# A recommender kernel's last block and its tower: dense features in the operand of layer 2's sums, the last layer with its vector stationary, the first layer in two parts

## The chip, the cores and the metric

The kernel runs on one core of a Trainium2 chip. The metric is the device time of one execution in microseconds (us): 603.23 us is the median of three executions of the kernel before, from 603.14 to 605.74. One more execution was recorded by the hardware profiler; its span, from the first to the last instruction, is 602.8 us, and its own device time is 604.58 us.

## The reference

512 samples. For each, 32 embedding rows of 32 numbers are gathered; three layers of feature crossing (a "CIN") follow, and a tower of three dense layers. The sizes are 128 outputs for layers 0 and 1 of the crossing, one for layer 2.

```python
e = stack([tbl_f[ids[:, f]] for f in range(32)], axis=1)      # 512 x 32 x 32
# crossing, layer by layer; h starts as e
z = relu(einsum('bhd,bmd,ohm->bod', h, e, W) + b)             # 128, 128, 1 outputs
# layers 0 and 1: first half goes on as h, second half is output; layer 2: all
z = sum(concatenate(outputs), axis=-1)                        # 64 + 64 + 1 numbers
h = concatenate([z, dense_ctx], axis=1)                       # 129 + 16 = 145
h = maximum(h @ W_top1 + b_top1, 0)                           # 145 -> 512
h = maximum(h @ W_top2 + b_top2, 0)                           # 512 -> 256
y = h @ W_top3                                                # 256 -> 1
```

## The kernel before

The samples are taken in 16 chunks of 32 samples (1024 columns, 32 samples by 32 numbers), four chunks to a group. Each engine has a program of its own, written out by hand, and semaphores tie them together; on each engine the order of the code is the order of execution. VectorE (DVE) forms products of features, ScalarE (ACT) copies sums out of PSUM with bias and ReLU and rounds products to the fp32r type, TensorE (PE) multiplies them with the weights. A plain fp32 matmul is two records in the profile, an fp32r matmul one. GpSimd gathers embedding rows, SyncE issues the stores and loads that spread them over the partitions.

`stages` runs one stage per chunk: layer 1 of this chunk, mixed with layer 0 of the next. In each of a stage's four steps PE runs `matmuls` (L809, eight records) and then `matmuls_parts` (L818). For each pair of chunks `layer2_q` (L885) multiplies layer 1's output by layer 2's weights, DVE multiplies the result with the features (`layer2`, L765), and `layer2_sum` (L896) adds over partitions; ACT's `copy_z2` (L531) and DVE's `sum_z2` (L770) leave `z2sum`, one number per sample, in which each of the rows of partitions 0 to 3, 32 to 35, 64 to 67 and 96 to 99 stands for other samples. `spread_z2` (L779) multiplies `z2sum` with a mask into `feat_z2`, 128 partitions by 512 samples, where each sample's number stands on one partition and zero on the rest. `wt1z` holds the one weight row of that number on all partitions, so that a matmul adds it to the tower's first layer.

The tower runs on two sets of samples: 0 to 447 (n = 0) and the last 64 (n = 1). Its first layer is four blocks of 128 outputs (`tower1(n, i)`), each of three matmuls into one bank: `feat` with `wt1a` (L903, the 128 sums of layers 0 and 1), `dense` with `wt1d` (L906, 16 partitions, the dense features) and `feat_z2` with `wt1z` (L910). The second layer is two blocks of four matmuls each (`tower2`, L957). In the third (`tower3`, L967) the hidden values of 128 samples are the stationary operand and the vector `wt3` of one column streams, once for each of the two halves of the 256 hidden values; the results lie down the partitions. ACT copies the outputs of the first two layers (L538) and the result (L600), and SyncE stores it (L458).

The tower of the first 448 samples stands inside the last stage: two blocks ahead of `matmuls` in step 1, two in step 2. What follows the last stage: three matmuls of `tower2(0, 0)`, `layer2_q` (it waits for ACT's copy h1 at L523), the fourth of `tower2(0, 0)` and one of `tower2(0, 1)`, `layer2_sum`, the other three of `tower2(0, 1)`, the four blocks of `tower1(1, i)`, `tower3(0)`, `tower2(1, 0)` and `tower2(1, 1)`, and `tower3(1)`.

At the start ACT issues 20 loads of weights and constants (L464), and PE and DVE wait for all of them; before any product the embedding rows have to be gathered, stored and loaded again.

Of the kernel before, what the change touches and what calls it, by code (L numbers as in the profile page):

```python
# [60 lines left out]
def build(nc, table, ids, dense_t, w0a, w0b, w16, w1, w2, bias_cin, b2, wt1a, wt1z, wt1d, bt1,  # L61
# [5 lines left out]
    with ExitStack() as ctx:  # L67
# [42 lines left out]
        dense = sb("dense", [NDENSE, B])  # L110
# [3 lines left out]
        y_sb = sb("y_sb", [P, NT])  # L114
# [28 lines left out]
        mask = sb("mask", [P, KC * 4])  # L143
# [111 lines left out]
        def bank2(i):  # L255
            return z1_ps[:, i, :]
# [97 lines left out]
        def _(sp):  # L354
# [102 lines left out]
            sp.wait_ge(s_ye, 1)  # L457
            sp.dma_start(y_out.rearrange("(p t) o -> p (t o)", t=NT), y_sb[:]).then_inc(s_out, 16)  # L458
# [3 lines left out]
        def _(act):  # L462
            for dst, src in loads:
                act.dma_start(dst, src).then_inc(s_w, 16)  # L464
# [79 lines left out]
            def copy_tower2(n, i):  # L544
                copy_tower(n, i, bank2(i), hid2, U2, bt2_sb, s_m2, s_m2e)
# [40 lines left out]
            nc.scalar.activation(y_sb[:, 0:1], bias_sb[:, 0:1], ACT.Relu).then_inc(s_table, 1)  # L586
# [7 lines left out]
            copy_tower2(0, 1)  # L594
            for i in range(U1 // P):
                copy_tower1(1, i)
            for i in range(U2 // P):
# [4 lines left out]
        @block.vector
        def _(dve):

            dve.wait_ge(s_ids, 16)
# [197 lines left out]
        def _(pe):  # L803
# [247 lines left out]
```

## Time and profile before

| | |
|---|---|
| device time, median of three | 603.23 us (603.14 to 605.74) |
| profiled execution: device time | 604.58 us |
| profiled execution: span | 602.8 us |
| PE busy | 573.5 us, 95% |
| DVE busy | 523.3 us, 87% |
| ACT busy | 280.1 us, 46% |
| the last stage's last matmul of L818 gives way to the tower | at 581.48 us |
| result copied (L600) | from 600.70 us, 0.17 us |

The page gives busy time by engine, a strip of 40 slices, and the chain of work that ended last. The trace can be asked for a stretch of one engine in order of time, for busy time and granted TensorE clock by stretches, and for the DMA queues. A matmul's busy time includes the way of its last column through the array and overlaps with the next, so what a matmul costs on PE is read as the distance from its start to the next one's start.

### The profile page before, as it was taken

How to read it: one execution, taken by the hardware profiler on the slowest of the kernel's cores; microseconds unless marked ns; L12 is line 12 of the kernel's file. 1: busy time of each engine (PE TensorE's matmuls, PEld its weight loads, DVE VectorE, ACT ScalarE, POOL GpSimd, SP SyncE). 2: the span in 40 equal slices, each digit the busy share in tenths (PEclk: the TensorE clock that was granted, in tenths of full speed). 3: DMA queues.
4: the chain of work that ended last, by engine and by line, in shares of the span. 5: the costliest groups of instructions: out<-in, count | busy, mean ns of one | idle time of the engine just before them, and what ended most of it. 6: DMA issues, size and time to landing. Idle time of an engine off the chain costs nothing.

```text
span 602.8 us, 5946 instructions
## 1 busy us (share of the span) xinstructions
PE 573.5 (95%) x1784; PEld 308.7 (51%) x1784; DVE 523.3 (87%) x302; ACT 280.1 (46%) x244; POOL 231.3 (38%) x135
## 2 busy tenths in 40 slices
PE   0669999999999999999999999999999999999998
PEld 0224555555554645555555546455555546455457
DVE  0439999999999999999999999999999899999520
ACT  0052656363737264462737263653627372733321
POOL 5775888867867363462807172000000000000000
PEclk9969999999999999999999999999999999999996
DMA  7785836555372817365564718274645627021000
GB/s 223 206 265 184 285 110 224 170 207 182 127 264 69 275 53 246 138 224 162 186 200 127 259 40 270 81 237 138 217 161 180 199 83 270 5 85 55 1 0 0
DMA packets 32672, 96.60 MB, mean 160 GB/s; under 512 B 9521, under 2 KB 19441, under 8 KB 28689
## 3 DMA queue, kind: packets, MB, share of 16 engines
q1 hardware_dynamic: 24624, 89.22, 44.4%
q10 hardware_dynamic: 3936, 5.10, 2.8%
q0 software_dynamic: 4096, 2.11, 2.2%
q8 instruction: 7, 0.11, 0.1%
q14 instruction: 9, 0.07, 0.0%
HBM read 91.15 MB, written 5.24 MB: 160 GB/s over the span
## 4 chain that ended last, share of the span: by engine, by line
PE 88%; DVE 3%; issue 3%; ACT 2%; DMA 2%; ACTq 1%; POOL 0%; SPq 0%; DVEq 0%
PE z_ps L809 49%; PE z_ps L818 31%; DVE prod L638 1%; PE z_ps L859 1%; PE z_ps L957 1%; PE z0b_ps L809 1%; ACT hid L492 1%; PE z_ps L848 1%; PE q_ps L885 1%; ACTq L314 1%; DVE raw L722 1%; DMA gathered<-in_table,rows_sb 1%; PE z0b_ps L967 1%; DMA xs_lo<-x_fields_first 1%; POOL gathered L333 0%
## 5 line engine op out<-in xcount | busy, mean ns | idle before, releaser
L809 PE MATMUL z_ps<-prod,w_sb 128*128 128x512 f32 x736 | 331.7, 597 | 6.1 <-DVE prod L638 5.8
L333 POOL DMA_INDIRECT gathered<-in_table,rows_now x96 | 192.9, 2009 | 104.1 <-DMA x_fields<-gathered 75.2
L809 PEld LDWEIGHTS z_ps<-prod,w_sb 128*128 128x128 f32 x736 | 139.1, 191 | 156.6 <-issue 146.4
L478 ACT ACTIVATE part_hi<-raw 128x512 fp32r<-128x512 f32 (+1 forms) x64 | 101.9, 1592 | 74.7 <-DVE raw L722 74.2
L745 DVE TENSOR_TENSOR part_lo<-raw,part_hi 128x512 fp32r<-128x512 f32 (+1 forms) x64 | 120.8, 1887 | 13.0 <-ACT part_hi L478 12.5
L492 ACT ACTIVATE hid<-z_ps,bias_sb 32x1024 f32<-32x1024 f32 (+1 forms) x90 | 99.6, 1107 | 58.7 <-PE z_ps L848 43.0
L818 PE MATMUL z_ps<-part_hi,w_hi 128*128 128x512 f32 x208 | 88.5, 501 | 0.0
L638 DVE TENSOR_TENSOR prod<-hid,xs_lo 128x2048 f32<-128x2048 f32 x32 | 73.1, 2285 | 4.1 <-ACT hid L492 4.1
L722 DVE TENSOR_TENSOR raw<-hid,xs_lo 128x2048 f32<-128x2048 f32 x32 | 73.1, 2284 | 2.1 <-ACT hid L492 2.1
L722 DVE TENSOR_TENSOR raw<-hid,xs_hi 128x2048 f32<-128x2048 f32 x32 | 73.2, 2287 | 0.0
L638 DVE TENSOR_TENSOR prod<-hid,xs_hi 128x2048 f32<-128x2048 f32 x32 | 73.1, 2284 | 0.0
L638 DVE TENSOR_TENSOR prod<-x,xs_lo 128x2048 f32<-128x2048 f32 x30 | 67.9, 2286 | 1.7 <-PE z_ps L809 1.7
L818 PE MATMUL z_ps<-part_lo,w_hi 128*128 128x512 f32 x208 | 66.2, 394 | 0.0
L818 PE MATMUL z_ps<-part_hi,w_lo 128*128 128x512 f32 x208 | 66.1, 393 | 0.0
L517 ACT ACTIVATE direct<-z_ps,bias_sb 64x1024 f32<-64x1024 f32 x16 | 17.7, 1108 | 92.3 <-PE z_ps L818 92.3
L818 PEld LDWEIGHTS z_ps<-part_hi,w_hi 128*128 128x128 f32 x208 | 38.5, 189 | 30.0 <-issue 26.0
L818 PEld LDWEIGHTS z_ps<-part_lo,w_hi 128*128 128x128 f32 x208 | 39.1, 188 | 11.9 <-issue 3.8
L818 PE MATMUL z_ps<-raw,w_odd 128*128 128x512 f32 x96 | 43.8, 593 | 0.0
L818 PEld LDWEIGHTS z_ps<-part_hi,w_lo 128*128 128x128 f32 x208 | 39.1, 188 | 8.9
L333 POOL DMA_INDIRECT gathered<-in_table,rows_sb x32 | 35.5, 1111 | 13.0 <-issue 8.8
L818 PEld LDWEIGHTS z_ps<-raw,w_odd 128*128 128x128 f32 x96 | 18.3, 191 | 22.9 <-issue 22.9
L752 DVE TENSOR_REDUCE feat<-direct 128x1024 f32 (+1 forms) x16 | 19.4, 1212 | 8.8 <-ACT direct L517 8.8
(74 smaller groups left out, 221.1 us busy)
## 6 DMA issues: line engine op xcount, KB each, us to landing
xs_hi<-x_fields SPq DMA_DIRECT2D x60, 512.0 KB, 5.9
xs_lo<-x_fields SPq DMA_DIRECT2D x56, 512.0 KB, 6.1
x<-x_fields SPq DMA_DIRECT2D x60, 128.0 KB
x<-x_fields SPq DMA_DIRECT2D x30, 256.0 KB, 7.2
x_fields<-gathered SPq DMA_DIRECT2D x30, 128.0 KB, 6.0
xs_hi<-x_fields_first SPq DMA_DIRECT2D x8, 256.0 KB, 5.6
xs_lo<-x_fields SPq DMA_DIRECT2D x8, 256.0 KB, 4.6
xq<-x_fields SPq DMA_DIRECT2D x60, 32.0 KB, 5.4
```

The lines of the kernel that those rows point to most:

```text
L314: eng.dma_start(to[q:P:G4, :, HC * h:HC * h + HC], bass.AP(row.tensor, row.offset, [[HC, F], [HC, tiles], [1, HC]])).then_inc(loaded, 16)
L333: pool.indirect_dma_start(out=gathered[:, k, i, :], out_offset=None, in_=table, in_offset=bass.IndirectOffsetOnAxis(ap=rows[:, i:i + 1], a ...
L478: nc.scalar.activation(flat(part_hi, i % SRING, i), flat(raw, i % RAWS, i), ACT.Copy).then_inc(s_part_hi, 1)
L492: return nc.scalar.activation(out, z[lo:lo + n, :], ACT.Relu, bias=bias_sb[lo:lo + n, 0:1])
L517: nc.scalar.activation(direct[0:H, r % 2, :], z[0:H, :], ACT.Relu, bias=bias_sb[0:H, 1:2]).then_inc(s_direct, 1)
L638: dve.tensor_tensor(prod[:, to, :, :], x0.unsqueeze(1).broadcast_to([P, 2, C]), x1, ALU.mult).then_inc(s_prod, 1)
L722: dve.tensor_tensor(raw[:, i % RAWS, :, :], hid[:, s, 1, :].unsqueeze(1).broadcast_to([P, 2, C]), xs, ALU.mult).then_inc(s_raw, 1)
L745: dve.tensor_tensor(flat(part_lo, i % SRING, i), flat(raw, i % RAWS, i), flat(part_hi, i % SRING, i), ALU.subtract).then_inc(s_part_lo, 1)
L752: dve.tensor_reduce(feat[:, bass.ts(c, NB)], direct[:, r % 2, :].rearrange("p (b d) -> p b d", d=D), AX.X, ALU.add).then_inc(s_dsum, 1)
L809: last = pe.matmul(out[:, half, :], weights[j], prod[:, at, j, HC * half:HC * half + HC], start=start and j == 0, stop=stop and j == 1)
L818: return pe.matmul(z1_banks(g, r)[:, half, :], w, p[:, at, j, HC * half:HC * half + HC], start=False, stop=ends)
L848: last = pe.matmul(z0_banks(g, r)[:, j, :], w16_parts[:, j, :], parts16[:], start=False, stop=True)
```

## The change

It touches the tower, the sums that feed it, and the store of the result; the loops over the chunks stay as they are, with other line numbers.

- The dense features no longer have a tile and a matmul of their own. They are loaded into partitions 4 to 19 of `feat_z2`, which the sums of layer 2 leave free, and their weights stand in the same rows of `wt1z`. So L906 is gone, 8 matmuls. `feat_z2` is zeroed whole at the very start by DVE, and the load of the dense features, now the last of 19, waits for that. `spread_z2` writes only the rows that carry sums, four partitions at a time, in 4 + 2 small instructions instead of 2 + 1, all behind `sum_z2`.
- In the last layer the vector `wt3` is stationary (one column) and the hidden values stream: 448 columns for n = 0 and 64 for n = 1, two matmuls each. The results lie along one partition, DVE copies 448 of them and ACT 64, and the store reads one partition. The samples are taken in their natural order.
- For the last 64 samples the first layer is split: `tower1_feat` runs ahead, beside `layer2_sum`, and `tower1_rest`, which needs the sums of layer 2, before the last three matmuls of `tower2(0, 1)`. `tower3(0)` moves behind `tower2(1, 0)` and `tower2(1, 1)`, which write to banks of their own.

```diff
-        dense = sb("dense", [NDENSE, B])
-        y_sb = sb("y_sb", [P, NT])
+        y_sb = sb("y_sb", [1, B])
...
-                 (ones[:], ones_in), (mask[:], mask_in), (dense[:], dense_t),
-                 (wt1a_sb[:], wt1a), (wt1z_sb[:], wt1z), (wt1d_sb[:], wt1d), (bt1_sb[:], bt1), (wt2_sb[:], wt2),
-                 (bt2_sb[:], bt2), (wt3_sb[:], wt3)]
+                 (ones[:], ones_in), (mask[:], mask_in),
+                 (wt1a_sb[:], wt1a), (wt1z_sb[:], wt1z), (bt1_sb[:], bt1), (wt2_sb[:], wt2),
+                 (bt2_sb[:], bt2), (wt3_sb[:], wt3), (feat_z2[4:4 + NDENSE, :], dense_t)]
...
-        def bank2(i):
-            return z1_ps[:, i, :]
+        def bank2(n, i):
+            return q_ps[:, 0, :] if n and i == 0 else s_ps if n else z1_ps[:, i, :]
+
+        def bank3(n):
+            return z0_ps[:, n, :]
...
-            sp.wait_ge(s_ye, 1)
-            sp.dma_start(y_out.rearrange("(p t) o -> p (t o)", t=NT), y_sb[:]).then_inc(s_out, 16)
+            sp.wait_ge(s_ye, 2)
+            sp.dma_start(y_out.rearrange("b o -> o b"), y_sb[:]).then_inc(s_out, 16)
...
             for dst, src in loads:
+                if src is dense_t:
+
+                    act.wait_ge(s_zero, 1)
...
-            copy_tower2(0, 1)
             for i in range(U1 // P):
                 copy_tower1(1, i)
+            copy_tower2(0, 1)
...
-            act.wait_ge(s_y, 1)
-            nc.scalar.activation(y_sb[:], s_ps[:, 0:NT], ACT.Copy).then_inc(s_ye, 1)
+            act.wait_ge(s_y, 2)
+            lo, hi = TB[1]
+            nc.scalar.activation(y_sb[:, lo:hi], bank3(1)[0:1, lo:hi], ACT.Copy).then_inc(s_ye, 1)
...
+            dve.memset(feat_z2[:], 0.0).then_inc(s_zero, 1)
             dve.wait_ge(s_ids, 16)
...
-            dve.memset(feat_z2[:, KC * NB * (NG - 1):B], 0.0).then_inc(s_zero, 1)
...
-                    spread_z2(0, P, 0, NG - 1, 0, KC)
-                    dve.wait_ge(s_spread, 1)
-                    spread_z2(0, H, NG - 1, NG, 0, 2)
+                    for k in range(KC):
+                        spread_z2(NG, k, 0, NG if k < 2 else NG - 1)
...
+            def spread_z2(ready, k, g0, g1):
+
+                dve.wait_ge(s_z2s, ready)
+                rows = slice(F * k, F * k + 4)
+                shape = [4, g1 - g0, 4, NBQ]
+                to = feat_z2[rows, KC * NB * g0:KC * NB * g1].rearrange("p (g k j b) -> p g k j b", k=KC, j=4, b=NBQ)
+                dve.tensor_tensor(to[:, :, k, :, :], z2sum[rows, g0:g1, :].unsqueeze(2).broadcast_to(shape),
+                                  mask[rows, :].unsqueeze(1).unsqueeze(3).broadcast_to(shape),
                                   ALU.mult).then_inc(s_spread, 1)
...
-            spread_z2(H, P, NG - 1, NG, 2, KC)
+            for k in range(2, KC):
+                spread_z2(NG + 1, k, NG - 1, NG)
+            dve.wait_ge(s_y, 1)
+            lo, hi = TB[0]
+            dve.tensor_copy(y_sb[:, lo:hi], bank3(0)[0:1, lo:hi]).then_inc(s_ye, 1)
...
-            def tower1(n, i):
+            def tower1_feat(n, i):
...
-                pe.matmul(bank1(n, i)[:, lo:hi], wt1d_sb[:, P * i:P * i + P], dense[:, lo:hi],
-                          start=False, stop=False)
-
-                pe.wait_ge(s_spread, n + 2)
+            def tower1_rest(n, i):
+
+                lo, hi = TB[n]
+                pe.wait_ge(s_spread, KC + 2 * n)
                 pe.matmul(bank1(n, i)[:, lo:hi], wt1z_sb[:, P * i:P * i + P], feat_z2[:, lo:hi],
                           start=False, stop=True).then_inc(s_m1, 1)
...
             def tower3(n):
...
-                for t in range(TB[n][0] // P, TB[n][1] // P):
-                    for k in range(U2 // P):
-                        last = pe.matmul(s_ps[:, t:t + 1], hid2[:, k, P * t:P * t + P], wt3_sb[:, k:k + 1],
-                                         start=(k == 0), stop=(k == U2 // P - 1))
-                return last
+                for k in range(U2 // P):
+                    last = pe.matmul(bank3(n)[0:1, lo:hi], wt3_sb[:, k:k + 1], hid2[:, k, lo:hi],
+                                     start=(k == 0), stop=(k == U2 // P - 1))
+                last.then_inc(s_y, 1)
...
+    wt1z = np.zeros((KC, F, U1), np.float32)
+    wt1z[:, :4, :] = wt1[O]
+    wt1z[0, 4:4 + NDENSE, :] = wt1[O + 1:]
```

How the work stands in a row on PE shows at three places. First, PE in the last stage, behind step 0 (x4 is four matmuls, and 128x448 what one writes). Before:

```order
L818 MATMUL z0_ps<-part_hi,w1_lo 128x512
L903 MATMUL z1_ps<-feat,wt1a_sb 128x448
L906 MATMUL z1_ps<-dense,wt1d_sb 128x448
L910 MATMUL z1_ps<-feat_z2,wt1z_sb 128x448
L903 MATMUL z1_ps<-feat,wt1a_sb 128x448
L906 MATMUL z1_ps<-dense,wt1d_sb 128x448
L910 MATMUL z1_ps<-feat_z2,wt1z_sb 128x448
L809 MATMUL z0_ps<-prod,w1_sb 128x512 x4
```

The same place now:

```order
L826 MATMUL z0_ps<-part_hi,w1_lo 128x512
L911 MATMUL z1_ps<-feat,wt1a_sb 128x448
L918 MATMUL z1_ps<-feat_z2,wt1z_sb 128x448
L911 MATMUL z1_ps<-feat,wt1a_sb 128x448
L918 MATMUL z1_ps<-feat_z2,wt1z_sb 128x448
L817 MATMUL z0_ps<-prod,w1_sb 128x512 x4
```

The matmul of 16 partitions between the two of 128 is gone; the same holds a step later for the other two blocks.

Second, PE right behind the last stage (`x4` with `wt2_sb` is the tower's second layer, `h1` with `w2_sb` layer 2 of the crossing). Before:

```order
L957 MATMUL z1_ps<-x4,wt2_sb 128x448 x3
L885 MATMUL q_ps<-h1,w2_sb 32x256 x8
L957 MATMUL z1_ps<-x4,wt2_sb 128x448 x2
L896 MATMUL z0b_ps<-qprod,ones 32x256 x2
L957 MATMUL z1_ps<-x4,wt2_sb 128x448 x3
L903 MATMUL q_ps<-feat,wt1a_sb 128x64
L906 MATMUL q_ps<-dense,wt1d_sb 128x64
L910 MATMUL q_ps<-feat_z2,wt1z_sb 128x64
```

The same place now:

```order
L966 MATMUL z1_ps<-x4,wt2_sb 128x448 x3
L893 MATMUL q_ps<-h1,w2_sb 32x256 x8
L966 MATMUL z1_ps<-x4,wt2_sb 128x448
L911 MATMUL z0_ps<-feat,wt1a_sb 128x64 x2
L904 MATMUL z0b_ps<-qprod,ones 32x256 x2
L911 MATMUL q_ps<-feat,wt1a_sb 128x64
L911 MATMUL z0b_ps<-feat,wt1a_sb 128x64
L966 MATMUL z1_ps<-x4,wt2_sb 128x448
L918 MATMUL q_ps<-feat_z2,wt1z_sb 128x64
L918 MATMUL z0b_ps<-feat_z2,wt1z_sb 128x64
L918 MATMUL z0_ps<-feat_z2,wt1z_sb 128x64 x2
```

The four matmuls with `feat` now stand on both sides of `layer2_sum`, and the four with `feat_z2` follow with one 448-column matmul between, where three stood before.

Third, PE at the program's end. Before:

```order
L903 MATMUL z0_ps<-feat,wt1a_sb 128x64
L906 MATMUL z0_ps<-dense,wt1d_sb 128x64
L910 MATMUL z0_ps<-feat_z2,wt1z_sb 128x64
L967 MATMUL z0b_ps<-wt3_sb,hid 128x1 x6
L957 MATMUL z1_ps<-x4,wt2_sb 128x64 x8
L967 MATMUL z0b_ps<-wt3_sb,hid 128x1 x2
```

The same place now:

```order
L966 MATMUL z1_ps<-x4,wt2_sb 128x448 x3
L966 MATMUL q_ps<-x4,wt2_sb 128x64 x4
L966 MATMUL z0b_ps<-x4,wt2_sb 128x64 x4
L976 MATMUL z0_ps<-hid,wt3_sb 1x448 x2
L976 MATMUL z0_ps<-hid,wt3_sb 1x64 x2
```

Six matmuls of one streamed column have become two of 448, and they stand between the second layer of the last samples and the last two matmuls.

## Rows read from the trace of the kernel before

**Rows 1.** From the page: busy time by engine.

```profile
PE 573.5 (95%) x1784; PEld 308.7 (51%) x1784; DVE 523.3 (87%) x302; ACT 280.1 (46%) x244; POOL 231.3 (38%) x135
```

**Rows 2.** Timeline of PE, last stage: start us, duration us, engine, line, operands, count.

```profile
552.28 0.92 PE L903 MATMUL z_ps<-feat,wt1a_sb 128*128 128x448 f32 x2
553.13 1.01 PE L906 MATMUL z_ps<-dense,wt1d_sb 16*128 16x448 f32 x2
554.07 1.02 PE L910 MATMUL z_ps<-feat_z,wt1z_sb 128*128 128x448 f32 x2
554.93 0.92 PE L903 MATMUL z_ps<-feat,wt1a_sb 128*128 128x448 f32 x2
```

**Rows 3.** Timeline of PE's weight loads (PEld) there; in brackets the idle time before.

```profile
553.12 0.29 PEld L906 LDWEIGHTS z_ps<-dense,wt1d_sb 16*128 16x128 f32 x2 [0.65 <-issue]
554.55 0.19 PEld L903 LDWEIGHTS z_ps<-feat,wt1a_sb 128*128 128x128 f32 x1 [0.19 <-issue]
```

**Rows 4.** Timeline of DVE in the last stage.

```profile
549.41 0.79 DVE L779 TENSOR_TENSOR feat_z<-z2sum,mask 128x384 f32<-128x384 f32 x2
550.13 1.20 DVE L752 TENSOR_REDUCE feat<-direct 128x32 f32<-128x1024 f32 x1
560.24 2.29 DVE L745 TENSOR_TENSOR part_lo<-raw,part_hi 128x2048 fp32r<-128x2048 f32 x1 [2.30 <-ACT part_hi L478]
```

**Rows 5.** Timeline of PE behind the last stage, to the last matmul.

```profile
581.48 2.42 PE L957 MATMUL z_ps<-x,wt_sb 128*128 128x448 f32 x6
584.07 0.67 PE L885 MATMUL q_ps<-h,w_sb 64*32 64x256 f32 x16 [0.17 <-ACT h L523]
584.67 1.77 PE L957 MATMUL z_ps<-x,wt_sb 128*128 128x448 f32 x4
586.37 0.63 PE L896 MATMUL z0b_ps<-qprod,ones 128*32 128x256 f32 x4
586.92 2.52 PE L957 MATMUL z_ps<-x,wt_sb 128*128 128x448 f32 x6
589.28 0.33 PE L903 MATMUL q_ps<-feat,wt1a_sb 128*128 128x64 f32 x2
593.06 2.67 PE L967 MATMUL z0b_ps<-wt_sb,hid 128*128 128x1 f32 x12
595.59 3.65 PE L957 MATMUL z_ps<-x,wt_sb 128*128 128x64 f32 x16
599.65 1.01 PE L967 MATMUL z0b_ps<-wt_sb,hid 128*128 128x1 f32 x4 [0.40 <-ACT hid L538]
```

**Rows 6.** Timeline of ACT and DVE behind the last stage.

```profile
584.83 0.69 DVE L765 TENSOR_TENSOR qprod<-q_ps,xq 128x512 f32<-128x512 f32 x1 [0.79 <-PE q_ps L885]
587.04 0.47 ACT L531 ACTIVATE z<-z0b_ps,b_sb 64x256 f32<-64x256 f32 x1 [0.68 <-PE z0b_ps L896]
587.54 0.42 DVE L770 TENSOR_REDUCE z2sum<-z 64x8 f32<-64x256 f32 x1 [2.02 <-ACT z L531]
587.99 0.22 DVE L779 TENSOR_TENSOR feat_z<-z2sum,mask 64x64 f32<-64x64 f32 x1
600.70 0.17 ACT L600 ACTIVATE y_sb<-z0b_ps 128x4 f32<-128x4 f32 x1 [1.10 <-PE z0b_ps L967]
```

**Rows 7.** Weight loads of 64-column matmuls at either clock, from the timeline.

```profile
590.85 0.30 PEld L910 LDWEIGHTS z0b_ps<-feat_z,wt1z_sb 128*128 128x128 f32 x2
595.52 3.53 PEld L957 LDWEIGHTS z_ps<-x,wt_sb 128*128 128x128 f32 x16
```

**Rows 8.** Stretches: length, PE, PEld, DVE, ACT, POOL busy, granted clock (PEclk), DMA share, GB/s.

```profile
592.00:593.00 1.00, 1.00 (x8) 0.86 (x8) 0.00 (x0) 0.31 (x1) 0.00 (x0) 0.98 0.00 0
593.00:594.00 1.00, 1.00 (x7) 1.00 (x6) 0.00 (x0) 0.31 (x1) 0.00 (x0) 0.50 0.00 0
```

**Rows 9.** DMA: the store of the result, KB and us to landing; GpSimd's queue, packets, MB, share.

```profile
out_y<-y_sb SPq DMA_DIRECT2D x1, 2.0 KB, 1.5
q0 software_dynamic: 4096, 2.11, 2.2%
```

More of the change, by code:

```diff
@@ L142, in build @@
         ones = sb("ones", [P, F])
-        mask = sb("mask", [P, KC * 4])
+        mask = sb("mask", [P, 4])
         z0_ps = ps("z0_ps", [P, 2, HC])
@@ L544, in copy_tower2 @@
             def copy_tower2(n, i):
-                copy_tower(n, i, bank2(i), hid2, U2, bt2_sb, s_m2, s_m2e)
+                copy_tower(n, i, bank2(n, i), hid2, U2, bt2_sb, s_m2, s_m2e)
             def stage(g, r):
@@ L584, in _ @@
             act.wait_ge(s_w, 16 * NLOADS)
-            nc.scalar.activation(y_sb[:, 0:1], bias_sb[:, 0:1], ACT.Relu).then_inc(s_table, 1)
+            nc.scalar.activation(y_sb[:, 0:1], bias_sb[0:1, 0:1], ACT.Relu).then_inc(s_table, 1)
             round_16(0, 0)
@@ L930, in stage @@
                         pe.wait_ge(s_z1e, c)
-                        tower1(0, 2 * i - 2)
-                        tower1(0, 2 * i - 1)
+                        for k in (2 * i - 2, 2 * i - 1):
+                            tower1_feat(0, k)
+                            tower1_rest(0, k)
                     matmuls(pairs1(g, r, i), ring1(g, r, i), z1_banks(g, r),
@@ L956, in tower2 @@
                         pe.wait_ge(s_m1e, U1 // P * n + k + 1)
-                    last = pe.matmul(bank2(i)[:, lo:hi], wt2_sb[:, k, P * i:P * i + P], hid1[:, k, lo:hi],
+                    last = pe.matmul(bank2(n, i)[:, lo:hi], wt2_sb[:, k, P * i:P * i + P], hid1[:, k, lo:hi],
                                      start=(k == 0), stop=(k == U1 // P - 1))
@@ L974, in _ @@
             tower2(0, 0, range(3, 4))
+            for i in range(2):
+                tower1_feat(1, i + 2)
+            layer2_sum((KC // 2) * NG, NG, range(2, KC))
+            for i in range(2):
+                tower1_feat(1, i)
             tower2(0, 1, range(0, 1))
-            layer2_sum((KC // 2) * NG, NG, range(2, KC))
+            for i in range(U1 // P):
+                tower1_rest(1, i)
             tower2(0, 1, range(1, 4))
-            for i in range(U1 // P):
-                tower1(1, i)
             pe.wait_ge(s_z2, NG + 1)
-            tower3(0)
             for i in range(U2 // P):
                 tower2(1, i)
-            tower3(1).then_inc(s_y, 1)
+            tower3(0)
+            tower3(1)
 def kernel(**inputs):
@@ L1010 @@
     wt1 = a["W_top1"]
-    ids = a["ids"].reshape(P, NT, F).transpose(1, 0, 2).reshape(NCH, 4, NBQ, F)
+    wt1z = np.zeros((KC, F, U1), np.float32)
+    wt1z[:, :4, :] = wt1[O]
+    wt1z[0, 4:4 + NDENSE, :] = wt1[O + 1:]
+    wt1z = wt1z.reshape(P, U1)
+    ids = a["ids"].reshape(NCH, 4, NBQ, F).copy()
     ids[0] = ids[0].reshape(2, 4, NBQ // 2, F).transpose(1, 0, 2, 3).reshape(4, NBQ, F)
```

18 lines of the change are left out of this document (5 added, 13 removed).

## The prediction, made before the changed kernel was run

> **What bounds the kernel now.** I read the busy times first: PE is busy for 573.5 of the 602.8 us, DVE for 523.3 [rows 1]. The change leaves the loops alone, so the question is what PE's row costs in two places: the last stage, where the tower of the first 448 samples stands between `matmuls` and `matmuls_parts`, and the 21 us behind it. So next came PE's timeline there, from start to start. In the last stage PE goes from matmul to matmul without a wait, and DVE waits for others, 2.30 us once, for ACT [rows 4]: PE is the bound. Behind it PE waits only 0.17 us for h1 and 0.40 us for ACT's last copy [rows 5]. So the chain of work that ended last lies on PE here, with ACT's copies as short links.
>
> The third view is the weight loads and the fourth the granted clock, because two of the prices hang on them. A block's three matmuls start at 552.28, 553.13 and 554.07, and the next block at 554.93 [rows 2]: 2.65 us a block. L906 with its 16 partitions takes 0.94 us, more than the 0.85 of L903 with 128. Its loads begin only when the matmul itself does, at 553.12, while the load for the L903 after L910 begins at 554.55, 0.38 us ahead of its matmul [rows 3]. So a change of shape between two matmuls exposes a load of about 0.1 us, both on the way in and on the way out. The clock is at 2.4 GHz (1.00) until 592.98 and at 1.2 GHz (0.50) from then on [rows 8]; from 589.28 PE had done nothing but 64-column matmuls, without a gap [rows 5].
>
> **The last stage: -4.6 us.** Six records of 448 columns take 586.92 to 589.28, 2.36 us with one exposed load [rows 5]; without the load of 0.11 that is 0.375 each. A block is now L911 and L918, four records of one shape: 1.50 us. Four blocks save 4 x (2.65 - 1.50) = 4.6 us. If L918's loads stayed exposed (it has a wait ahead of it), the block would be 0.85 + 0.86 = 1.71 [rows 2] and the saving 3.8; that is the lower end. What could eat it: DVE must have the operands ready. The spreads took 0.72 us from start to start (549.41 to 550.13) and the feature sums end at 551.33, 0.95 us ahead of L903 at 552.28 [rows 2, 4]. The new spreads are four, each of at most 128 elements a partition, so each lies near the 0.22 us of 64 elements [rows 6] and below the 0.57 left for the 384-element one; I take 0.25, in all 1.0, and 0.1 for the wait for `sum_z2` now ahead of the first. The sums end at 551.7, still in time. Later, `part_lo` and `part_hi` of steps 2 and 3 hang on the same tower blocks through ACT, so they move earlier with PE; the one at 560.24 had waited for ACT, which had waited for a tower block [rows 4]. So the 4.6 arrives whole.
>
> **The tail, step by step.** Count from 581.48, the first L957; before, the result is copied at 600.87, which is 19.4. Now:
>
> - Up to the end of `layer2_q` nothing moves (584.67, 3.2). One 448-column matmul with its exposed load: 0.85, to 4.0.
> - A 64-column matmul has loads longer than its passes. At 2.4 GHz two loads take 0.30 together and one 0.19, so they follow each other by 0.11; at 1.2 GHz sixteen take 3.53, 0.22 each [rows 7]. At full clock such a matmul costs 0.22, at half 0.44. Two of them: to 4.5.
> - `layer2_sum`, 586.37 to 586.92, 0.55: to 5.0; ACT can read it 0.67 after its start, at 5.15 [rows 5, 6]. Two 64-column matmuls with an exposed load, 0.55: to 5.6; one of 448 columns: to 6.3.
> - Meanwhile ACT, then the sum on DVE (0.50 and 0.45 from start to start) bring the spreads to 6.1 and two spreads of at most 0.22 each to 6.55 [rows 6]. PE waits for 0.3. Four 64-column matmuls: to 7.5. Here a small wait is new; behind it only the tower is queued.
> - Three of 448 columns, 2.25: to 9.75. `tower2(1)`, sixteen records of 0.11: to 11.5. ACT has copied the first layer's 64 columns long before, and its two copies of the second layer are covered by `tower3(0)`: that takes away the 0.40.
> - `tower3(0)`: four records of 448 columns, 1.5 and 0.1 for the shape: to 13.1. `tower3(1)`: four of 64 columns with one-column loads, between 0.05 and 0.11 each, 0.3: to 13.4.
> - DVE reads 448 columns on one partition from 13.25 on. No row has this; nearest are the 0.69 us of 512 columns from PSUM [rows 6] and below them the 0.22 of 64. I take 0.6: 13.85. ACT's copy, 0.17 before, ends at the same moment. Before, four columns did it in 0.17, so this part costs.
>
> The store then goes as before, 1.5 us to landing [rows 9], from one partition instead of 128; I take no difference, bounds -0.3 and +0.5. The tail thus saves 19.4 - 13.9 = 5.5 us. Where it comes from: 0.107 on each of 32 records that ran at half clock, 3.4 us, and 2.1 us from removed loads, the removed L906 and the wait.
>
> The swap itself is no gain of work. `tower3(0)` was twelve loads, at full clock 12 x 0.11 = 1.3 us, and is now 1.5. The Trainium skill ("TensorE: Matmul & The Clock Gate", LDWEIGHTS) says that a weight load's time goes by its columns, 128 / 1.2 ns, and that a matmul takes as long as the columns that it streams, however few it fills: by that rule streaming 448 columns into one output speaks against this change, by 0.2 us, as the rows have it too.
>
> The start: one ACT issue fewer and 32 KB less load. PE and DVE wait for the loads, but the first products wait for the gathered rows, so I take 0, bounds -0.3 and +0.3. DVE's memset at the very start stands where it waited for the indices.
>
> **The sum.** 4.6 + 5.5 = 10.1 us: 604.58 - 10.1 = 594.5 by the profiled execution, 603.23 - 10.1 = 593.1 by the median, which is 1.35 lower. What differs between the executions is not shown; the moment at which the clock falls may. In an execution of the old kernel where it falls 1.6 us later, half of that, 0.8, is saved already, and the change brings less. I forecast **594.0**, the middle of the two.
>
> **Rivals.**
>
> *The clock falls earlier.* The new tail has a stretch of mixed small matmuls from 4.0 to 7.5. If they already bring the clock to half, and it stays there, `tower2(1)` costs 3.5 instead of 1.75, `tower3(0)` 3.0 instead of 1.5 and the rest 0.3: 3.5 us lost, 597.5. For it: the old tail fell with PE busy all the time. Against: it took 3.7 us of nothing but 64 columns, and here 448-column matmuls stand between; the longest pure run is 1.75. The Trainium skill (same page, its part on oscillation) names gaps without matmuls as what gates the clock. Here the row shows no gap before the fall, so the measurement decides; by the page alone the clock would stay up. Chance 0.16.
>
> *Loads stay exposed.* The waits between the two halves of a block, or other shapes than I think, keep each load in the open: 0.8 in the last stage, and 0.1 on each of 16 small matmuls in the tail: 2.4 lost, 596.4. Against: L903 has a wait ahead of it as well and is loaded ahead [rows 3]. Chance 0.09.
>
> *It doesn't do what it says.* The spreads come too late for L911, or the split tower gives its gain back in the wait for the spreads. The cover is 0.95 us in the one place; to lose the gain the six spreads would need over 1 us each. At that, 601. Chance 0.02.
>
> *Slower: the store in pieces.* The result now leaves one partition. If it goes out as 512 pieces of four bytes behind each other on one queue, each costs about what a piece of GpSimd's gathers does: 2.2% of 16 x 602.8 us over 4096 packets is 52 ns. 512 of them are 26.6 us: 594 + 25 = 619. It decides from 200 pieces in a row on (10.1 / 0.052). Against: source and destination are both contiguous, and the old store was 128 pieces in 1.5 us. Chance 0.02.
>
> **How the numbers follow.** The forecast has 0.71. Its own range goes from 592.2 (the median's 593.1, with store, start and DVE's copy 0.3 better each) to 596. The rivals at 596.4 and 597.5 belong inside, so that no more than 2 in 10 are left out: **592.2 to 597.8**. A measurement can tell about 0.5%, 3 us, from no change. Faster than 600.2: 0.71 + 0.16 + 0.09 = 0.96; within 0.5%: 0.02; slower: 0.02.
>
> **What would show it.** In the profile after: no L906, the four blocks at 1.50 us each (1.71: exposed loads); the feature sums on DVE still before L911; 64-column matmuls at 0.22 us or 0.44; the wait of PE before the first L918 of 64 columns at 0.3; the clock at 1.00 until `tower3(1)`; DVE's copy near 0.6; landing of the store near 1.5. The forecast is wrong if the clock falls before the last eight L966, or if the result's copy lies more than 14.5 us behind the first L966.

## The result, and the profile after

The changed kernel took 596.36 us (median of four executions, 595.5 to 597.25), the kernel before 604.11 (four executions, 603.14 to 605.74). The ratio is 0.987 with a 95% interval of 0.985 to 0.990: 7.75 us faster. The forecast was 594.0 with a range of 592.2 to 597.8. The direction and the range were right; the size was 2.4 us too large (10.1 forecast). The kernel before spreads more than the changed one: over 31 executions it took 601.62 to 605.74 us with a median of 603.51, over eight the changed kernel took 595.32 to 597.25. So the gain is known to about 1 us. The profiled execution after took 597.25 us with a span of 595.1, 7.7 less than the 602.8 of before, so these two traces can be laid beside each other.

Busy time by engine on the page, as in [rows 1]:

```profile
PE 566.0 (95%) x1760; PEld 301.7 (51%) x1760; DVE 524.7 (88%) x306; ACT 279.3 (47%) x244; POOL 235.4 (40%) x135
```

PE has lost 7.5 us of busy time and stays the bound. PE in the last stage, timeline, as in [rows 2]:

```profile
554.77 0.92 PE L911 MATMUL z_ps<-feat,wt1a_sb 128*128 128x448 f32 x2
555.52 0.91 PE L918 MATMUL z_ps<-feat_z,wt1z_sb 128*128 128x448 f32 x2
556.27 0.92 PE L911 MATMUL z_ps<-feat,wt1a_sb 128*128 128x448 f32 x2
557.02 0.92 PE L918 MATMUL z_ps<-feat_z,wt1z_sb 128*128 128x448 f32 x2
```

A block goes from 554.77 to 556.27, 1.50 us, with no exposed load between its halves. But it starts at 554.77, where the old one started at 552.28 [rows 2]: 2.49 us were lost on the way there, in loops that the change does not touch.

DVE's spreads in the last stage and the sums behind them, as in [rows 4]:

```profile
551.89 1.16 DVE L784 TENSOR_TENSOR feat_z<-z2sum,mask 4x128 f32<-4x128 f32 x4
553.08 1.22 DVE L756 TENSOR_REDUCE feat<-direct 128x32 f32<-128x1024 f32 x1
```

The four take 1.19 us from start to start, 0.30 each, and the sums end at 554.30, 0.47 ahead of L911: hidden, with half of the old cover left. PE behind the last stage, as in [rows 5]:

```profile
579.50 2.42 PE L966 MATMUL z_ps<-x,wt_sb 128*128 128x448 f32 x6
582.09 0.67 PE L893 MATMUL q_ps<-h,w_sb 64*32 64x256 f32 x16 [0.17 <-ACT h L527]
582.68 1.02 PE L966 MATMUL z_ps<-x,wt_sb 128*128 128x448 f32 x2
583.54 0.55 PE L911 MATMUL z_ps<-feat,wt1a_sb 128*128 128x64 f32 x4
584.02 0.62 PE L904 MATMUL z0b_ps<-qprod,ones 128*32 128x256 f32 x4
585.07 0.97 PE L966 MATMUL z_ps<-x,wt_sb 128*128 128x448 f32 x2
586.11 0.43 PE L918 MATMUL q_ps<-feat_z,wt1z_sb 128*128 128x64 f32 x2
587.05 2.47 PE L966 MATMUL z_ps<-x,wt_sb 128*128 128x448 f32 x6
589.36 1.00 PE L966 MATMUL q_ps<-x,wt_sb 128*128 128x64 f32 x8
591.18 1.89 PE L976 MATMUL z_ps<-hid,wt_sb 128*1 128x448 f32 x8
```

ACT, DVE and SyncE at the end, and two stretches with the granted clock (PEclk is the fourth value from the right, before the DMA share), as in [rows 6] and [rows 8]:

```profile
592.88 0.61 DVE L808 COPY y_sb<-z_ps 1x448 f32<-1x448 f32 x1 [6.83 <-PE z_ps L976]
593.11 0.21 ACT L605 ACTIVATE y_sb<-z_ps 1x64 f32<-1x64 f32 x1 [1.50 <-PE z_ps L976]
593.52 0.31 SPq L459 DMA_DIRECT2D out_y<-y_sb  x1
590.00:592.00 2.00, 2.00 (x15) 1.35 (x14) 0.00 (x0) 0.82 (x3) 0.00 (x0) 1.00 0.00 0
592.00:594.00 2.00, 1.07 (x7) 0.30 (x5) 0.61 (x1) 0.21 (x1) 0.00 (x0) 1.00 0.00 0
```

(L808 is DVE's copy, L605 ACT's, L459 SyncE's store.) The clock is at 1.00 up to the end of the work; in the kernel before it was at 0.50 from 592.98 on [rows 8]. The sixteen 64-column records from 589.36 on take 1.82 us, the old ones took 4.06 up to the start of the third layer, with a wait in it [rows 5].

So the 7.7 us split, by these two traces:

| stretch | before | after | difference | forecast |
|---|---|---|---|---|
| start and loops, up to the tower's first matmul | 552.28 | 554.77 | +2.49 | 0 |
| last stage, from there to the second layer | 29.20 | 24.73 | -4.47 | -4.6 |
| tail, to the end of the result's copy | 19.39 | 13.99 | -5.40 | -5.5 |
| from there to the end of the span | 1.93 | 1.61 | -0.32 | 0 |

The two terms that the prediction worked out came as forecast. The first row is what it had put at nothing.

### The profile page after: what moved, and what is told of

It reads as the page before. It is cut to its first block, busy times and chain, and to the rows that moved or that the text cites. A ratio compares the mean times of both kernels' runs of the same rounds, so it can differ in the third digit from the quotient of the medians.

```text
span 595.1 us, 5900 instructions
## 1 busy us (share of the span) xinstructions
PE 566.0 (95%) x1760; PEld 301.7 (51%) x1760; DVE 524.7 (88%) x306; ACT 279.3 (47%) x244; POOL 235.4 (40%) x135
## 4 chain that ended last, share of the span: by engine, by line
PE 87%; DMA 3%; DVE 3%; ACT 2%; issue 2%; SPq 1%; POOL 0%; DVEq 0%; ACTq 0%
PE z_ps L817 49%; PE z_ps L826 31%; DVE prod L643 1%; PE z0b_ps L817 1%; ACT hid L496 1%; DMA x_fields_first<-gathered 1%; DMA gathered<-in_table,rows_sb 1%; DMA xs_lo<-x_fields_first 1%; PE z_ps L856 1%; PE q_ps L893 1%; DVE raw L727 1%; SPq L309 1%; PE z_ps L966 1%; POOL gathered L334 0%; PE z0b_ps L904 0%
## 5 line engine op out<-in xcount | busy, mean ns | idle before, releaser
L817 PE MATMUL z_ps<-prod,w_sb 128*128 128x512 f32 x736 | 331.0, 596 | 6.8 <-DVE prod L643 6.5
L826 PE MATMUL z_ps<-part_hi,w_hi 128*128 128x512 f32 x208 | 89.1, 503 | 0.0
L826 PE MATMUL z_ps<-part_lo,w_hi 128*128 128x512 f32 x208 | 66.8, 396 | 0.0
L826 PE MATMUL z_ps<-part_hi,w_lo 128*128 128x512 f32 x208 | 66.5, 394 | 0.0
L826 PEld LDWEIGHTS z_ps<-part_hi,w_hi 128*128 128x128 f32 x208 | 38.4, 189 | 30.3 <-issue 26.1
L826 PEld LDWEIGHTS z_ps<-part_lo,w_hi 128*128 128x128 f32 x208 | 39.1, 188 | 12.6 <-issue 3.8
L826 PEld LDWEIGHTS z_ps<-part_hi,w_lo 128*128 128x128 f32 x208 | 39.0, 188 | 9.6
L826 PE MATMUL z_ps<-raw,w_odd 128*128 128x512 f32 x96 | 43.8, 592 | 0.0
L334 POOL DMA_INDIRECT gathered<-in_table,rows_sb x32 | 38.4, 1201 | 13.0 <-issue 9.4
L826 PEld LDWEIGHTS z_ps<-raw,w_odd 128*128 128x128 f32 x96 | 18.2, 190 | 23.0 <-issue 22.7
```

The source lines that it names most:

```text
L334: pool.indirect_dma_start(out=gathered[:, k, i, :], out_offset=None, in_=table, in_offset=bass.IndirectOffsetOnAxis(ap=rows[:, i:i + 1], a ...
L817: last = pe.matmul(out[:, half, :], weights[j], prod[:, at, j, HC * half:HC * half + HC], start=start and j == 0, stop=stop and j == 1)
L826: return pe.matmul(z1_banks(g, r)[:, half, :], w, p[:, at, j, HC * half:HC * half + HC], start=False, stop=ends)
```

## The experiments

Of the first row's 2.49 us, 0.69 lie before 41 us, at DVE's first product with `hid`, layer 1's input. Before, then after:

```profile
40.00 2.34 DVE L638 TENSOR_TENSOR prod<-hid,xs_lo 128x2048 f32<-128x2048 f32 x1 [4.05 <-ACT hid L492]
40.69 2.29 DVE L643 TENSOR_TENSOR prod<-hid,xs_lo 128x2048 f32<-128x2048 f32 x1 [3.16 <-ACT hid L496]
```

From this product to the tower's first matmul, the stretch called "the loops" from here on, it is 512.28 us before and 514.08 after, 1.80 more. PE's groups show where: the fp32r matmuls of L818, now L826. Before, then after (busy us and mean ns of one behind the bar):

```profile
L818 PE MATMUL z_ps<-part_hi,w_hi 128*128 128x512 f32 x208 | 88.5, 501 | 0.0
L818 PE MATMUL z_ps<-part_lo,w_hi 128*128 128x512 f32 x208 | 66.2, 394 | 0.0
L818 PE MATMUL z_ps<-part_hi,w_lo 128*128 128x512 f32 x208 | 66.1, 393 | 0.0
```

```profile
L826 PE MATMUL z_ps<-part_hi,w_hi 128*128 128x512 f32 x208 | 89.1, 503 | 0.0
L826 PE MATMUL z_ps<-part_lo,w_hi 128*128 128x512 f32 x208 | 66.8, 396 | 0.0
L826 PE MATMUL z_ps<-part_hi,w_lo 128*128 128x512 f32 x208 | 66.5, 394 | 0.0
```

Together that is 1.6 us more for the same 624 matmuls. Nothing about them was changed but the place of their weights in SBUF, the memory that the engines read: with `dense` gone (2048 bytes of each partition) and `y_sb` grown from 32 allotted bytes to 2048, every tile from `w0_sb` to `w1_lo` stands 32 bytes lower. `w1_hi` went from byte 209376, 32 behind a multiple of 64, to 209344, a multiple of 64. That became the first theory; the rival was that the two traces simply differ as executions do. The first four kernels were run beside each other and beside the kernel before.

**e1_again.** No edit.

> The changed kernel once more. Two traces so far: behind the start it stands 0.69 us later than the one before, and drifts by 1.7 us more over the loops, 231 to 234 ns between fp32r matmuls where 228 to 231 stood before. Theory A (both belong to this kernel): they come back, the fourth gather lands 5.5 us after its issue, the tower starts 2 us or more later than 552.3, time near 596. Rival (they belong to one execution): the drift is gone, or the gather lands near 4.1 us, time near 594.

596.44 us (595.32 to 596.89), the kernel before 602.69 over seven executions beside it: 6.25 us less, where the first comparison had 7.75. In its trace the tower starts at 552.80. The fp32r matmuls are again 231 to 234 ns apart and the loops take 514.09 us, so the drift belongs to the kernel. The start does not: DVE's product with `hid` stands at 38.70 this time, two us earlier than in the first trace, with the same code, and the fourth gather landed 4.52 us after its issue, between theory and rival. So half of theory A fell: the 0.69 us at the start can be an execution's and need not be the change's.

**e2_pad32.**

```diff
+        pad = sb("pad", [P, 8])
         w0_sb = sb("w0_sb", [P, SLO, O])
```

> The changed kernel with an unused tile of 32 bytes per partition ahead of the weights, so that the fp32r weights of layer 1 stand at the same distance from a 64-byte boundary as before the change, which had moved them by 32 bytes. Theory A (the drift comes from where the weights stand): fp32r matmuls again 228 to 231 ns apart, and 1.7 us less than the changed kernel in the same call. Rival (it does not): 231 to 234 ns and the same time within 0.4 us.

594.30 us (593.63 to 594.51), 2.1 less than e1_again and 8.4 less than the kernel before beside it. The loops take 512.24 us again. PE's groups:

```profile
L827 PE MATMUL z_ps<-part_hi,w_hi 128*128 128x512 f32 x208 | 88.4, 500 | 0.0
L827 PE MATMUL z_ps<-part_lo,w_hi 128*128 128x512 f32 x208 | 66.2, 393 | 0.0
L827 PE MATMUL z_ps<-part_hi,w_lo 128*128 128x512 f32 x208 | 66.0, 393 | 0.0
```

They are back at what they took before the change. 32 unused bytes give 2.1 us.

**e3_late_loads.**

```diff
-                 (wt1a_sb[:], wt1a), (wt1z_sb[:], wt1z), (bt1_sb[:], bt1), (wt2_sb[:], wt2),
-                 (bt2_sb[:], bt2), (wt3_sb[:], wt3), (feat_z2[4:4 + NDENSE, :], dense_t)]
+                 (bt1_sb[:], bt1), (bt2_sb[:], bt2), (wt3_sb[:], wt3)]
+        late = [(wt1a_sb[:], wt1a), (wt1z_sb[:], wt1z), (wt2_sb[:], wt2), (feat_z2[4:4 + NDENSE, :], dense_t)]
...
                 copy_z1(g, r)
+                if isinstance(g, int) and KC * g + r == 1:
+                    act.wait_ge(s_zero, 1)
+                    for dst, src in late:
+                        act.dma_start(dst, src).then_inc(s_late, 16)
```

PE waits for these four ahead of the tower's first matmul (these lines are left out here). The weights stand as in the changed kernel.

> The changed kernel, but the four loads that only the tower needs (wt1a, wt1z, wt2, dense features; 1.06 MB of 2.6) are issued after the second chunk's stage. Theory (the gathers' landing is late because of these loads): the fourth gather lands in 3.5 us or less, the first store is issued before 12 us, and the time falls by 1.5 to 3 us. Rival (the start is bound by the gathers and their stores themselves): first store at 13.5 as now, time within 0.5 us of the changed kernel.

595.16 us (594.70 to 595.36), 1.3 less than e1_again, just under the 1.5 to 3 us that were expected. But the step by which it was to come did not show: the fourth gather landed after 3.83 us, not 3.5 or less, the first store was issued at 12.28 us, not before 12, and in other kernels with the loads unmoved it was issued anywhere from 11.95 to 13.55. DVE's product with `hid` stands at 38.65, and the loops take 514.12 us as in e1_again, so the gain lies in the start. It is small and its mechanism open.

**e4_merge_only.** The kernel before with `dense` moved into `feat_z2`, the spreads and the loads as changed, and nothing else. Its weights `w1_hi` stand 32 bytes behind a multiple of 64, as before.

> The kernel before with the first part of the change alone: dense features in feat_z2, small spreads; third layer, order and store as before. Theory: the last stage's four blocks at 1.50 us each, 4.6 us less there; in the tail the eight 64-column matmuls of the last first layer at 0.22 us each at full clock, 3.8 down to 2.0, so 1.8 less, and the clock then falls later; 4.6 + 1.8 = 6.4 us, up to 1.5 given back by the later start: 598 against 603.2 to 604. Rival (the last stage's gain is not on the chain): under 3 us in all.

597.41 us (594.48 to 597.67). The loops take 512.28 us, as before. Last stage from 552.07 to 576.67, 24.60: 4.6 us saved, as worked out. Its tail, and the stretch in which its clock falls:

```profile
584.47 0.33 PE L903 MATMUL q_ps<-feat,wt1a_sb 128*128 128x64 f32 x2
584.64 0.39 PE L908 MATMUL q_ps<-feat_z,wt1z_sb 128*128 128x64 f32 x2
586.20 1.45 PE L965 MATMUL z0b_ps<-wt_sb,hid 128*128 128x1 f32 x12
587.51 3.05 PE L955 MATMUL z_ps<-x,wt_sb 128*128 128x64 f32 x16
590.96 1.01 PE L965 MATMUL z0b_ps<-wt_sb,hid 128*128 128x1 f32 x4 [0.40 <-ACT hid L538]
588.00:590.00 2.00, 2.00 (x13) 2.00 (x12) 0.00 (x0) 0.31 (x1) 0.00 (x0) 0.55 0.00 0
```

The eight 64-column matmuls take 1.73 us (584.47 to 586.20) where twelve took 3.78 [rows 5], the twelve third-layer loads 1.31, as forecast at full clock. The clock still falls, at 588.2 in this trace. One of the four executions took 594.48 with a mean granted clock of 0.991 where the other three had 0.984 or 0.985 and 597.2 or more. That fits a clock that fell later in it, or not at all, but it has no trace, and the store is another candidate for a part of the 3 us: its landing took 3.0 us in this trace and 1.5 in that of the kernel before. The merge alone brings more than half of the gain: 5.3 us of the 8.4 of e2_pad32, whose weights also stand off the multiples of 64.

Then the rest of the change was taken apart, each kernel with the weights where the 32 bytes put them, so against 594.30. e5_late_pad, e6_old_tower3 and e7_old_order_pad ran at another time than e2_pad32, beside executions of the kernel before with a median of 604.40; their loops agree with those of e2_pad32 within 0.1 us (512.23, 512.30 and 512.29).

**e5_late_pad.** e2_pad32 and e3_late_loads in one.

> Both remedies in one: the 32 unused bytes ahead of the weights (alone 594.3) and the tower's loads behind the second chunk's stage (alone 595.2, against 596.4 of the changed kernel). Theory (two causes of their own, 2.1 and 1.3 us): 593.0, fp32r matmuls 228 to 231 ns apart. Rival (the late loads only had luck at the start): 594.3.

593.38 us (592.85 to 593.69), 0.982 of the kernel before with an interval of 0.979 to 0.985: the fastest kernel of this study, 3.0 us below the changed one. The 0.9 between it and e2_pad32 is in the direction of e3, less than its 1.3. DVE's product with `hid` stands at 38.61: the two kernels with late loads have the two earliest of thirteen traces.

**e6_old_tower3.** The third layer's swap undone, and with it the copy and the store of the result and the order of the samples; the rest kept, with an unused tile that holds the weights in place. Its main part:

```diff
-                for k in range(U2 // P):
-                    last = pe.matmul(bank3(n)[0:1, lo:hi], wt3_sb[:, k:k + 1], hid2[:, k, lo:hi],
-                                     start=(k == 0), stop=(k == U2 // P - 1))
+                for t in range(TB[n][0] // P, TB[n][1] // P):
+                    for k in range(U2 // P):
+                        last = pe.matmul(bank3(0)[:, t:t + 1], hid2[:, k, P * t:P * t + P], wt3_sb[:, k:k + 1],
+                                         start=(k == 0), stop=(k == U2 // P - 1))
```

> The changed kernel with the last layer as before (hidden values stationary, one column streamed, result down the partitions, ACT's copy of four columns, store from 128 partitions), but in its new place, and with the weights where they stood before, so it is to be compared with the 594.3 of e2_pad32. Theory of the prediction (the swap is no gain of work: 12 loads at 0.11 = 1.3 us against 1.5 + 0.1, and DVE's copy of 0.6 goes): the same as e2_pad32 or up to 0.5 us faster, as long as the clock stays up. Rival (the swap is what brings the tail's gain, through shorter work or by keeping the clock): 1 to 3 us slower, the clock at half before the end.

595.51 us (595.37 to 596.21), 1.2 slower than e2_pad32, so neither theory. The trace separates it:

```profile
588.97 1.90 PE L974 MATMUL z_ps<-wt_sb,hid 128*128 128x1 f32 x16
590.91 0.17 ACT L605 ACTIVATE y_sb<-z_ps 128x4 f32<-128x4 f32 x1 [1.42 <-PE z_ps L974]
591.11 0.38 SPq L460 DMA_DIRECT2D out_y<-y_sb  x1
span 594.1 us, 5915 instructions
```

The second layer's first matmul stands at 577.38 and the store's issue at 591.11, 13.73 us; in e2_pad32 it is 576.38 to 590.41, 14.03. So the old form is 0.30 us shorter up to the store, as the prediction had it, and the clock was at 1.00 to the last matmul. But from the issue to the end of the span it took 2.99 us against 1.59. (Another 1.0 us between these two traces is the start, the product with `hid` at 40.49 against 39.54.) 1.4 less 0.3 is 1.1, near the 1.2 of the medians, so the loss is put down to the store, by one trace.

**e7_old_order_pad.** The order behind the last stage undone on PE and ACT, the rest kept; `bank3(0)` moves to `z1_ps[:, 0, :]`, since the old order would have two engines in one bank.

```diff
-            for i in range(2):
-                tower1_feat(1, i + 2)
-            layer2_sum((KC // 2) * NG, NG, range(2, KC))
-            for i in range(2):
-                tower1_feat(1, i)
             tower2(0, 1, range(0, 1))
+            layer2_sum((KC // 2) * NG, NG, range(2, KC))
+            tower2(0, 1, range(1, 4))
             for i in range(U1 // P):
+                tower1_feat(1, i)
                 tower1_rest(1, i)
-            tower2(0, 1, range(1, 4))
             pe.wait_ge(s_z2, NG + 1)
+            tower3(0)
             for i in range(U2 // P):
                 tower2(1, i)
-
-            tower3(0)
             tower3(1)
```

> e2_pad32 with the order before the change behind the last stage: the first layer of the last 64 samples in one piece, third layer of the first 448 ahead of the last second-layer block; everything else as changed. Theory (order takes away a wait of 0.4 us and spreads the small matmuls, so that the clock stays up): at full clock 0.1 to 0.5 us slower than e2_pad32; if the clock falls, up to 3 us slower. Rival (order hides the sums of layer 2 behind work): over 1 us slower with the clock up.

594.64 us (593.97 to 595.91), 0.34 slower than e2_pad32, not separable from it but where theory put it. In its trace the clock fell at 590.81, past the last matmul, and from the second layer's first matmul (576.04) to the copy's end (590.30) it took 14.26 us against 14.00 in e2_pad32:

```profile
589.67 0.38 PE L977 MATMUL z_ps<-hid,wt_sb 128*1 128x64 f32 x4 [0.41 <-ACT hid L543]
590.09 0.21 ACT L606 ACTIVATE y_sb<-z_ps 1x64 f32<-1x64 f32 x1 [0.47 <-PE z_ps L977]
```

The wait of 0.41 is back, and DVE's copy of 0.61 is hidden instead. The new order trades one for the other.

**e8_before_shift.** The kernel before with the tile of 32 bytes, by the edit of e2_pad32.

> The kernel before with 32 unused bytes ahead of the weights, so that the fp32r weights stand on a multiple of 64 bytes, where the change had put them. Theory (where these weights stand costs 2 to 3 ns on each of 624 fp32r matmuls): 231 to 234 ns apart and 1.7 to 2.1 us slower than the kernel before. Rival (what matters in the changed kernel is something else that the unused tile also moved): no difference.

605.84 us against 604.40 beside it (ten and thirteen executions), ratio 1.0032 with an interval of 1.0015 to 1.0049: 1.9 us slower by the ratio, 1.4 by the medians. The loops take 513.90 us against 512.28, 1.6 more. The same unused tile that speeds the changed kernel slows the one before. The effect goes with the place of the weights, not with the change.

**e9_two_stores.** e2_pad32 with twelve stores behind its own, to memory of their own.

```diff
             sp.wait_ge(s_out, 16)
+            for i in range(6):
+                sp.dma_start(many[i], feat_z2[:, 0:4]).then_inc(s_out, 16)
+                sp.wait_ge(s_out, 32 * i + 32)
+                sp.dma_start(one[i], y_sb[:]).then_inc(s_out, 16)
+                sp.wait_ge(s_out, 32 * i + 48)
```

> e2_pad32, and behind its store six more pairs of stores to memory of their own, each waited for: 128 partitions by four numbers (as the result left before the change), then one partition by 512 (as now). So far, from issue to the end of the span, the first form took 1.9, 3.0 and 3.4 us in three kernels, the second 1.6 in six. Theory (the form sets it): the second form is 0.3 to 1.5 us shorter in each pair and varies less. Rival (it was the moment, a memory page or the end of the program): both alike within 0.1 us.

SyncE's timeline, each store issued when the one ahead of it has landed:

```profile
592.67 0.36 SPq L465 DMA_DIRECT2D many_rows<-feat_z  x1
594.12 0.22 SPq L467 DMA_DIRECT2D one_row<-y_sb  x1
595.24 0.35 SPq L465 DMA_DIRECT2D many_rows<-feat_z  x1
596.74 0.22 SPq L467 DMA_DIRECT2D one_row<-y_sb  x1
597.86 0.35 SPq L465 DMA_DIRECT2D many_rows<-feat_z  x1
...
605.53 0.35 SPq L465 DMA_DIRECT2D many_rows<-feat_z  x1
608.03 0.22 SPq L467 DMA_DIRECT2D one_row<-y_sb  x1
```

From 128 partitions a store takes 1.42 to 1.50 us to the next issue, once 2.50; from one partition 1.12 or 1.13 in five cases, and 1.17 for the kernel's own store at 591.50. So the one-row store is 0.3 us shorter, and the other one is now and then over 1 us longer than itself. That fits the 0.32 in the first table and, with the long landings of 3.0 us in e4_merge_only and 2.6 in e6_old_tower3 against 1.5 in the kernel before and 1.4 in e8_before_shift, e6's 1.4. What makes a landing long is not shown.

**e10_pad_lo.** e2_pad32 with 32 more bytes between the two weight tiles.

```diff
+        pad_lo = sb("pad_lo", [P, 8])
         w1_lo = sb("w1_lo", [P, NS, O], F32R)
```

> e2_pad32 with 32 more unused bytes between w1_hi and w1_lo: the weights w1_hi stand 32 bytes behind a multiple of 64 (as before the change), w1_lo on a multiple of 64 (as the change left both). Theory (it is the read of the weights themselves): only the group with w_lo and what follows it gets longer, its 208 matmuls by 2 to 3 ns each, busy time of the group with w_hi as in e2_pad32; 0.5 to 0.7 us slower than e2_pad32. Rival (another tile behind the weights is what matters): no group changes, or all.

595.13 us (594.69 to 596.23), 0.8 slower than e2_pad32. PE's groups:

```profile
L828 PE MATMUL z_ps<-part_hi,w_hi 128*128 128x512 f32 x208 | 88.9, 502 | 0.0
L828 PE MATMUL z_ps<-part_hi,w_lo 128*128 128x512 f32 x208 | 66.8, 396 | 0.0
L828 PE MATMUL z_ps<-part_lo,w_hi 128*128 128x512 f32 x208 | 66.5, 395 | 0.0
```

The group with `w_lo` rises by 0.8, more than it did in the changed kernel; the two with `w_hi`, whose tile has not moved, by 0.5 and 0.3. All three groups grew, which is also what the rival said, and the loops take 513.69 us, 1.45 more than in e2_pad32: moving `w1_lo` and the tiles behind it brings four fifths of the whole effect by the loops and two fifths by the medians, where a third was expected. So the step from "the place of these tiles" to "the read of each weight tile by itself" is not shown. The loads of one matmul run beside the matmul before it, which may be how a neighbour is touched; no run here shows that.

**e11_pad96.** As e2_pad32, with 96 bytes.

> The changed kernel with 96 unused bytes instead of 32 ahead of the weights: again 32 bytes behind a multiple of 64, but at another place of 128 bytes. Theory (64 is what counts): 228 to 231 ns between fp32r matmuls and about the 594.3 of e2_pad32. Rival (128 counts): 231 to 234 ns and 596.4.

One execution, 593.76 us; the three groups take 88.4, 65.9 and 65.7 us. If only the place within 128 bytes counted, it should have been slow. But the loops take 511.63 us, 0.6 less than in e2_pad32, so being off a multiple of 64 is not the whole rule; what the rest is stays open.

The distances behind these readings are medians over 60 to 530 us from one fp32r matmul's start to the next, for four pairs of neighbours: `w_hi` with `part_hi` to `part_lo`, `part_lo` to `w_lo`, and within the groups `part_lo` and `w_lo`.

| kernel | `w1_hi` at a multiple of 64 | ns between starts | loops, us |
|---|---|---|---|
| before | no | 229, 231, 231, 228 | 512.28 |
| e2_pad32 | no | 229, 231, 232, 229 | 512.24 |
| e11_pad96 | no | 230, 227, 230, 227 | 511.63 |
| after | yes | 233, 234, 232, 231 | 514.08 |
| e8_before_shift | yes | 234, 234, 234, 234 | 513.90 |
| e10_pad_lo | no, `w1_lo` yes | 233, 233, 233, 235 | 513.69 |

The last column is the cleanest measure: the kernels with the same places repeat it within 0.1 us whatever their start and tail (e1_again 514.09, e3_late_loads 514.12; e4_merge_only 512.28, e9_two_stores 512.26), while the medians of whole executions move by a microsecond and more.

## Why the prediction was right, and where its size was off

**The bound.** Right: PE's row in the last stage and the tail carried the gain, and DVE and ACT hid what they were given.

**The last stage.** 4.47 us between the two traces, 4.6 forecast; 29.20 to 24.60, 4.60, in e4_merge_only and e2_pad32. The 0.13 between are the same drift, since this stage has fp32r matmuls too. The load of L918 is hidden behind L911 although a wait stands ahead of it: the rival that loads stay exposed fell on 1.50 us a block. The spreads were 0.30 each where 0.25 was taken, inside the cover.

**The tail.** Step by step it held: the first 64-column matmul of L911 at 4.04 (forecast 4.0), `layer2_sum` at 4.52 (4.5), the wait for the spreads 0.29 (0.3), the last second-layer matmuls from 9.86 (9.75) to 11.68 (11.5), the copy done at 13.99 (13.85). (The wait is what is left between 585.07, two records of 0.375, and 586.11.) The price of a 64-column matmul was 0.22, with 0.11 a record, which two loads in 0.30 us against one in 0.19 had shown [rows 3, 7]; sixteen records in 1.82 us are 114 ns each. The Trainium skill ("TensorE: Matmul & The Clock Gate", LDWEIGHTS) gives the time of a weight load as its columns divided by 1.2, which is 107 ns for 128; the trace is 7 ns above that.

**The clock.** The rival "falls earlier" did not occur in any of the nine traces of the changed order; in the kernels with the old order it fell at 588.2 (e4_merge_only), at 595.1 (e8_before_shift), past the work (e7_old_order_pad) and at 592.98 before. The old tail's half clock was 3.4 of the 5.5 us by the prediction's working, and it is the least even part: of the executions of the kernel before beside e5 to e8, two took 601.9 and 602.0 us with a mean clock of 0.987 and 0.990, and five took 604.4 to 605.2 with 0.980 to 0.982. Which part of that mean belongs to the start and which to the end these numbers don't tell: the start has half clock too, about 14 us of it before 60 us in the traces before and after and about 7 in e2_pad32 (mean of 20 to 60 us 0.83 and 0.91). The store's landing is a third part that varies. So the spread of the kernel before has at least three sources, and the runs don't divide it.

**The step that failed** is the sentence that the change leaves the loops alone. Its code does; its tiles do not. The drift of 1.8 us over the loops, 2.1 by the medians of e1 and e2, was put at nothing. With it put right by 32 unused bytes the kernel takes 594.30, against the 594.0 of the forecast. That closeness is in part luck: beside the kernel before it is 8.4 us less where 10.1 were forecast, for the kernel before then had a median of 602.69. By the traces, 602.8 and 592.0 us of span, it is 10.8.

**The start.** Taken as 0 with bounds of 0.3. The product with `hid` varies from 38.6 to 41.2 us over thirteen traces with and without the change. It waits for ACT's copy into `hid`, as the lines above show, and that copy for PE (before, ACT had waited 2.57 us for L866), whose clock is at half for a part of this time (0.50 in the mean from 30 to 35 us before, 0.74 after). The prediction had looked only at the gathered rows. The value can't be told from 0, but the bounds were far too narrow for one execution.

**The store.** Taken as 0 with 0.3 as its good end, and that is what it came to between the two traces; the old form's long landings, up to 1.5 us more, were not seen in the one landing that the trace of before had [rows 9]. The rival in which the store breaks into 512 pieces in a row fell: it takes 1.12 us.

**The swap.** Right that it is no gain of work (0.30 us more up to the store, e6). Its worth is the store, as far as one trace of e6 shows.

## What to carry to other kernels

When a change removes or resizes a tile, compare the addresses of the tiles behind it, above all of operands that PE loads hundreds of times; a shift of 32 bytes cost this kernel a quarter of what the change could bring (2.1 of 8.4 us), and shows as groups of untouched lines that all grew by a few parts in a thousand. Fold a small operand into the free rows of one that is already loaded: what goes is not its share of rows but a full pass and the exposed loads on either side. A tail of narrow matmuls is bound by its weight loads and can drop the clock even when PE is never idle, so cut such matmuls first and read the clock there in more than one execution.

## What the runs showed of the hardware that was not expected

- fp32r matmuls of 512 columns whose weights start on a multiple of 64 bytes in a partition of SBUF stand up to 7 ns further apart than with weights 32 bytes behind one (231 to 234 against 227 to 232 ns by the medians, 1.6 to 1.9 us in about 513), in both directions: e2 and e11 took it away, e8 brought it to the kernel before. Moving only `w1_lo` and what stands behind it brings most of it (e10), so which reads meet is open. Plain fp32 matmuls of L809, whose weights moved too, did not change: 331.7 us before and 331.0 after for 736 records.
- A store of 2 KB from 128 partitions took 1.42 to 1.50 us and once 2.50 to the next issue, from one partition 1.12 or 1.13 in each of five. The Trainium skill ("DMA: Bandwidth & Descriptors", Rules for kernel authors) says of loads that the form with 128 partitions has more and smaller descriptors for the same bytes, and leaves open which form is faster; for these stores it is the one row.
- The granted clock fell behind PE work without any gap, when this had been matmuls of 64 columns and fewer alone: in the kernel before [rows 5, 8], in e4_merge_only and in e8_before_shift. It was at 1.00 to the last matmul in the nine traces of the changed order, eight of them with 448-column matmuls between. But in e6_old_tower3 the last 3.6 us (587.24 to 590.87) are such narrow matmuls alone as well, and the clock held to their end, so the 448-column matmuls are not shown to be what kept it up.
